# Batch norm in another order, and the start and end of a head attention regrouped over banks and engines

## The diff under test

In batch norm, a buffer is loaded again once it is transposed, ScalarE copies two of four transposed tiles, and the reciprocal root of the token variance is taken for each half image instead of once for all 64 columns at the end. The constants of the block attention are loaded within batch norm, those of the head attention within the block attention; a tile `shared` that lives through all stages holds them, and earlier the input images and four gather buffers. In the head attention, the weights are transposed through six banks, the fills of the first image alternate between two banks, the first kept head's weights have a load and a scaling of their own, and the value projections stand between the score tiles. For the last image, residual and output copies go to ScalarE, each normalisation and every other row's finish to VectorE, and the output transposes use two other banks. In the loop, some fills change their steps, and of two in a step the first stands ahead of the scores.

```diff
+        shared = sb(whole, "shared", [4, CORNERS * C])
...
+        head_consts = {"w_t": part[0].rearrange("p (w o c) -> p w o c", w=3, o=CH),
+                       "w_r": part[1].rearrange("p (o h) -> p o h", o=CH), "b_r": part[2],
+                       "b_v": part[3].rearrange("p (o q) -> p o q", o=CH),
+                       "slot_ids": part[4].rearrange("p (s h) -> p s h", s=KEPT),
+                       "head_ids": part[5].rearrange("p (s h) -> p s h", s=KEPT),
+                       "before": part[6].rearrange("p (a b) -> p a b", a=HEADS),
+                       "rows": part[7].rearrange("p (r c) -> p r c", r=3)}
+        b_quarters = part[8].rearrange("p (i o w) -> p i o w", i=P // HD, o=CH)
+        head_loaded = sem("e_head_loaded")
...
             @block.sync
             def _(sp):
+                def turn(n, u, first):
+                    if not first:
+                        sp.wait_ge(transposed, GROUP * (2 * n + u - 1))
+                    sp.dma_start(x_in[u][:], x_img[n, :, :, u * WIDE:(u + 1) * WIDE]).then_inc(x_loaded[u], 16)
                 sp.dma_start(gamma[:], io["gamma"]).then_inc(consts, 16)
                 sp.dma_start(beta[:], io["beta"]).then_inc(consts, 16)
-                with sp.Fori(0, BATCH) as n:
+                for u in range(2):
+                    turn(0, u, True)
+                for tile, name in block_consts:
+                    sp.dma_start(tile[:], io[name]).then_inc(block_loaded, 16)
+                with sp.Fori(1, BATCH) as n:
                     for u in range(2):
-                        sp.wait_ge(x_free, 2 * n + u + 1)
-                        sp.dma_start(x_in[u][:], x_img[n, :, :, u * WIDE:(u + 1) * WIDE]).then_inc(x_loaded[u], 16)
+                        turn(n, u, False)
+                def root(n, u):
+                    group = bass.ds(TILES * n + GROUP * u, GROUP)
+                    pool.wait_ge(token_var, 2 * n + u + 1)
+                    nc.gpsimd.tensor_tensor(token_rstd[:, group], tvar[:, group], neg_half[:, 0:GROUP],
+                                            ALU.pow).then_inc(token_done, 1)
+                def turn(n, u, first):
+                    pool.wait_ge(act_ready, 2 * n + u + 1)
+                    pool.wait_ge(x_loaded[u], 16 * (n + 1))
+                    nc.gpsimd.tensor_tensor(x_in[u][:], x_in[u][:], act_out[u][:], ALU.add).then_inc(summed, 1)
+                    if not first:
+                        root(n - 1, u)
...
-                pool.wait_ge(token_var, 1)
-                nc.gpsimd.tensor_tensor(token_rstd[:], tvar[:], neg_half[:], ALU.pow).then_inc(token_done, 1)
+                halves(pool, turn)
+                for u in range(2):
+                    root(LAST, u)
+                def turn(n, u, first):
+                    c = Chain(dve, lchain, 3 * (2 * n + u))
+                    for i in range(GROUP // 2, GROUP):
+                        count = TILES * n + u * GROUP + i
+                        dve.wait_ge(transposed, count + 1)
+                        tile = tps[u * GROUP + i][:, 0:C]
+                        nc.vector.tensor_copy(y[:, bass.ds(count, 1)].rearrange("p n o q -> p (n o q)"), tile)
+                        last = nc.vector.bn_stats(tst[:, i], tile)
+                    c.step(last)
+                    dve.sem_inc(measured, 1)
+                    dve.wait_ge(copied, 2 * n + u + 3)
+                    dve.nop(nofuse=True)
+                    for i in range(GROUP // 2):
+                        tile = y[:, bass.ds(TILES * n + u * GROUP + i, 1)].rearrange("p n o q -> p (n o q)")
+                        last = nc.vector.bn_stats(tst[:, i], tile)
+                    c.step(last, apart=True)
+                    for i in range(GROUP):
+                        last = nc.vector.bn_aggr(tmv[:, i], tst[:, i])
+                    c.step(last)
+                    group = bass.ds(TILES * n + u * GROUP, GROUP)
+                    nc.vector.tensor_copy(token_stats[:, group], tmv[:])
+                    nc.vector.tensor_scalar(tvar[:, group], tmv[:, :, 1], 1e-5, None, ALU.add).then_inc(token_var, 1)
...
+                def copies(n, u):
+                    for i in range(GROUP // 2):
+                        count = TILES * n + u * GROUP + i
+                        act.wait_ge(transposed, count + 1)
+                        act.nop(nofuse=True)
+                        last = nc.scalar.activation(y[:, bass.ds(count, 1)].rearrange("p n o q -> p (n o q)"),
+                                                    tps[u * GROUP + i][:, 0:C], ACT.Copy)
+                    last.then_inc(copied, 1)
+                gelu(0, 0)
+                gelu(0, 1)
+                copies(0, 0)
+                with act.Fori(1, BATCH) as n:
+                    gelu(n, 0)
+                    copies(n - 1, 1)
+                    gelu(n, 1)
+                    copies(n, 0)
+                copies(LAST, 1)
-                    for u in range(2):
-                        pe.wait_ge(summed, 2 * n + u + 3)
-                        for i in range(GROUP):
-                            count = TILES * n + u * GROUP + i
-                            pe.wait_ge(tps_free, count + 1)
-                            for o in range(CH):
-                                last = nc.tensor.transpose(tps[u * GROUP + i][:, o * P:(o + 1) * P],
-                                                           x_in[u][:, o, i * P:(i + 1) * P], ident[:])
-                            last.then_inc(transposed, 1)
+                def turn(n, u, first):
+                    pe.wait_ge(summed, 2 * n + u + 3)
+                    pe.wait_ge(measured, 2 * n + u + 1)
+                    pe.wait_ge(copied, 2 * n + u + 1)
+                    for i in range(GROUP):
+                        for o in range(CH):
+                            last = nc.tensor.transpose(tps[u * GROUP + i][:, o * P:(o + 1) * P],
+                                                       x_in[u][:, o, i * P:(i + 1) * P], ident[:])
+                        last.then_inc(transposed, 1)
...
             def _(sp):
-                sp.dma_start(w_qkv[:], io["w_qkv"]).then_inc(consts, 16)
-                sp.dma_start(w_proj[:], io["w_proj"]).then_inc(consts, 16)
-                sp.dma_start(rot_a[:], io["rot_cos"]).then_inc(consts, 16)
-                sp.dma_start(rot_b[:], io["rot_sin"]).then_inc(consts, 16)
-                sp.dma_start(w_ln[:], io["w_ln"]).then_inc(consts, 16)
-                sp.dma_start(causal[:], io["causal"]).then_inc(consts, 16)
+                for name, tile in head_consts.items():
+                    sp.dma_start(tile[:], io[name]).then_inc(head_loaded, 16)
+                for q in range(P // HD):
+                    sp.dma_start(b_quarters[HD * q:HD * (q + 1)],
+                                 io["b_qk"].rearrange("(i d) o w -> d i o w", d=HD)).then_inc(head_loaded, 16)
...
-    H_STEPS = [(0, 1), (0, 2), (0, 2), (0, 3), (0, 3), (0, 4), (0, 4), (0, 5)]
-    MEAN_STEPS = [(0, 6), (0, 7), (1, 1)]
-    LOGIT_STEP = (1, 2)
-    ROUTER_STEPS = [(1, 3), (1, 4), (1, 5), (1, 6)]
-    V_STEPS = [(3, 5), (4, 5), (5, 1), (5, 3)]
+    H_STEPS = [(0, 0), (0, 1), (0, 2), (0, 2), (0, 3), (0, 4), (0, 4), (0, 5)]
+    MEAN_STEPS = [(0, 6), (0, 7), (1, 3)]
+    LOGIT_STEP = (1, 4)
+    ROUTER_STEPS = [(1, 5), (1, 6), (1, 7), (2, 3)]
+    V_STEPS = [(4, 0), (5, 0), (5, 1), (5, 3)]
     def fills(s, c, tail, prep):
         out = []
-        if c == 5 and (s + 1 < KEPT or prep):
-            out.append(("row", s + 1))
         if tail and c in (1, 3) and 1 <= s <= 4:
             out.append(("out", 2 * (s - 1) + c // 3))
...
+        if c == 5 and (s + 1 < KEPT or prep):
+            out.append(("row", s + 1))
...
-    FIRST = ([("wt", i) for i in range(9)] + [("bvt", 0)] + [("h", t) for t in range(TILES)] + [("logit", 0), ("x", 0)]
-             + [("v", k) for k in range(TILES // 2)] + [("x", 1), ("row", 0), ("x", 2)])
-    FINAL = [("out", 0), ("out", 1)]
-    for k in range(2, TILES):
-        FINAL += [("turned", k - 2), ("out", k)]
-    FINAL += [("turned", TILES - 2), ("turned", TILES - 1)]
+    FIRST = ([("h", t) for t in range(TILES)] + [("logit", 0), ("x", 0), ("x", 1)]
+             + [("v", k) for k in range(TILES // 2)] + [("row", 0), ("x", 2)])
+    FINAL = [("out", k) for k in range(TILES)]
...
+        spare = [b_s[0][:], b_s[1][:]] + [b_next[f][:, HALF * i:HALF * (i + 1)] for f in range(2) for i in range(2)]
...
-                        sp.dma_start(w_kept[u][:, s:s + 1], w_all[:, bass.ds(at, 1)]).then_inc(w_loaded, 16)
+                        alone = isinstance(n, int) and n == 0 and s == 0
+                        sp.dma_start(w_kept[u][:, s:s + 1], w_all[:, bass.ds(at, 1)]).then_inc(
+                            first_loaded if alone else w_loaded, 16)
...
-                for q in range(4):
-                    sp.dma_start(b_quarters[HD * q:HD * (q + 1)],
```

(220 more changed lines are left out.)

163 lines of the change are left out of this document (72 added, 91 removed).

## The program it belongs to

```python
x = x + gelu(batch_norm(deform_conv(group_norm(x))))   # gelu of the error function
t = to_tokens(x)                                       # 8 x 1024 tokens x 384
t = t + block_attention(layernorm(t))                  # 64 blocks of 128 tokens, 12 heads, causal
h = layernorm(t)

# head attention, for each image
logits = h.mean(axis=1) @ Wr + br
top_idx = top_k(logits, 6)                             # 6 of 12 heads are kept
m = hard + logits - logits                             # 1 for a kept head, 0 for the others
q, k, v = ((h @ W + b) * m for W, b in (q, k, v))      # 12 heads of 32
ctx = softmax(q @ k.T / sqrt(32)) @ v
z = layernorm(ctx @ Wo + bo + h) * ln_g + ln_b
out = from_tokens(t + z)
```

## The kernel as it stood

| what | value |
|---|---|
| median of 3 runs | 3857.49 us (3842.32 to 3862.11) |
| profiled execution | 3876.09 us, span 3874.2 us |
| PE / PEld busy | 88% / 50% |
| DVE / ACT / POOL busy | 71% / 58% / 37% |
| mean granted TensorE clock | 0.923 of full speed |

### Profiler output for the unedited kernel

How to read it: one execution, slowest core, us unless ns; L and a number is a source line. 1 busy time by engine, 2 the same in 40 slices (tenths; PEclk the granted TensorE clock), 3 DMA queues, 4 the chain that set the end, 5 groups by cost and what they waited for, 6 DMA issues and landing times. The chain is left out here.

```text
span 3874.2 us, 65115 instructions
## 1 busy us (share of the span) xinstructions
PE 3394.2 (88%) x17998; PEld 1954.8 (50%) x17998; DVE 2754.6 (71%) x5166; ACT 2243.2 (58%) x5328; POOL 1418.2 (37%) x1498
## 2 busy tenths in 40 slices
PE   7979999999999999449999999658888888888885
PEld 3434444444444444238888888423443444444432
DVE  4478888888888888648888888436666667566663
ACT  3344444444444444327777777427776777777782
POOL 2144444444444443332222222110244252443446
PEclk9989999999999999669999999768998988888996
DMA  9999989899898998310000000112132222322221
GB/s 363 369 358 335 339 324 355 330 343 334 329 341 338 351 336 305 96 68 17 16 18 16 16 18 16 63 52 61 49 93 68 62 65 71 82 62 59 58 63 41
DMA packets 230568, 647.38 MB, mean 167 GB/s; under 512 B 31142, under 2 KB 127942, under 8 KB 229958
## 3 DMA queue, kind: packets, MB, share of 16 engines
q0 software_dynamic: 82944, 453.02, 31.2%
q1 hardware_dynamic: 147398, 191.91, 16.0%
HBM read 520.21 MB, written 79.18 MB: 155 GB/s over the span
## 5 line engine op out<-in xcount | busy, mean ns | idle before, releaser
L603 DVE SCALAR_TENSOR_TENSOR b_mix<-b_got,b_weight,b_mix 128x384 f32<-128x384 f32 x1728 | 1060.5, 620 | 232.1 <-ACT b_mix L626 140.2
L668 PE MATMUL b_acc<-b_sampled,b_w 128*128 128x512 f32 x2592 | 1210.9, 594 | 0.0
L559 POOL DMA_INDIRECT b_got<-corner_table,b_index x576 | 585.4, 1016 | 776.0 <-DVE b_mix L603 624.1
L1862 DVE TENSOR_REDUCE e_neg_top<-e_next 128x1 f32<-128x1024 f32 x384 | 468.8, 1223 | 242.6 <-PE e_next L2131 213.1
L668 PEld LDWEIGHTS b_acc<-b_sampled,b_w 128*128 128x128 f32 x2592 | 449.2, 191 | 347.5 <-issue 347.5
L635 ACT ACTIVATE b_sampled<-b_tps 128x384 f32<-128x384 f32 x576 | 282.1, 490 | 567.7 <-PE b_tps L686 567.7
L2008 ACT ACTIVATE e_prob<-e_s 128x512 f32<-128x512 f32 x768 | 417.0, 598 | 193.5 <-PE e_s L2143 190.7
L1993 ACT ACTIVATE e_unused<-e_next,e_neg_top 128x1024 bf16<-128x1024 f32 x384 | 429.4, 1118 | 130.2 <-DVE e_neg_top L1862 119.0
L626 ACT ACTIVATE b_mix<-b_got,b_weight 128x384 f32<-128x384 f32 x576 | 354.3, 615 | 159.1 <-ACT b_sampled L635 105.1
L686 PEld LDWEIGHTS b_tps<-ident,b_mix 128*128 128x128 f32 x1728 | 223.0, 142 | 370.3 <-issue 325.9
L2131 PE MATMUL e_next<-e_stack 96*128 96x512 f32 x768 | 316.5, 497 | 55.9 <-DMA e_stack<-e_low 30.4
(11 more groups left out here) (195 smaller groups left out, 5041.5 us busy)
## 6 DMA issues: line engine op xcount, KB each, us to landing
corner_table<-y SPq DMA_DIRECT2D x32, 1536.0 KB, 14.9
e_stack<-e_high SPq DMA_DIRECT2D x384, 64.0 KB, 2.0
a_x<-in_x SPq DMA_DIRECT2D x8, 1536.0 KB, 10.1
c_x<-in_x SPq DMA_DIRECT2D x16, 768.0 KB, 4.4
tokens<-y SPq DMA_DIRECT2D x64, 192.0 KB, 1.9
e_tok<-tokens SPq DMA_DIRECT2D x8, 1536.0 KB, 7.5
e_stack<-e_low SPq DMA_DIRECT2D x192, 64.0 KB, 2.0
e_w_t<-tokens SPq DMA_DIRECT2D x8, 1536.0 KB, 8.1
```

The costliest lines, as they stand in the source:

```text
L559: nc.gpsimd.indirect_dma_start(out=got[t % SLOTS][:], out_offset=None, in_=table[:, :], in_offset=bass.IndirectOffsetOnAxis(ap=index[g][:, ...
L603: ins = nc.vector.scalar_tensor_tensor(dst[:], src[:, q * C:(q + 1) * C], weight[g][:, q, k, i:i + 1], dst[:], ALU.mult, ALU.add)
L668: last = nc.tensor.matmul(acc[g][co][:], w_conv[:, k, ci, co * P:(co + 1) * P], sampled[s % 2][:, ci], start=(k == 0 and ci == 0), stop=(k ...
L1862: nc.vector.reduce_max(neg_top[s % 2][:, t:t + 1], b_next[t % 2][:], AX.X, negate=True).then_inc(top_ready, 1)
```

## Forecast, written ahead of the run

Three stretches were taken as not limited by TensorE, the head attention loop as nearly so. Batch norm 27, first image 41, last image 29 and loop 7 sum to 104 us: 3857 becomes 3753; predicted 3755 us, 3725 to 3790.

## Timing with the edit

The changed kernel takes 3711.79 us (median of 4 runs, 3701.4 to 3714.32) against 3859.8 us before. The profiled execution took 3714.32 us.

What follows compares the result with a forecast made beforehand.

Steps and rivals of the forecast that it cites:

- the loop's term: Head attention loop: spread fills may give 1 us in each of seven images, an uncertain 7 us.
- spread fills: Head attention loop: the fills moved to other steps, priced at perhaps 1 us an image.
- a danger: Loop: moved fills hold the bank ahead of the scores; images stretch, seven lose 122 us, time 3882 us; slower 0.02.
- Batch norm: Batch norm stage: shorter turns and a shorter path behind the last turn, less an input delay, gain 27 us.
- The root and the wait for constants: Behind batch norm's last turn: 10.6 and 11.1 us leave the path but for about 2 us, so 20 us.
- The turns: Batch norm: earlier reload and two copies off VectorE (1.1 us a turn) give 0.6 us a turn, 10 us together.
- the early constants: Batch norm: constants loaded early delay the second turn's input by some 3 us.
- First image: Start of the head attention: earlier weights and h, one head's load, and value projections between score tiles gain 41 us.
- The mean of the tokens: First image: weights pass while the image loads, eight h through two banks end near 2504, not 2532.3: 28 us.
- the load of one head ahead of the others: First image: one head's load in place of six ahead of the projection gives 8 us.
- the scores between value projections: First image: value projections placed between the score tiles give 5 us.
- Last image: Tail: set by GpSimd, which keeps roughly 6.5 us for two rows, VectorE less; falls to some 36 us, gaining 29.

## Review

### Why the prediction was wrong

The forecast was 3755 us, from 97 us for batch norm, the first image and the last image, and 7 us for the loop of the head attention; the kernel takes 3711.8 us.

**The step that failed is the loop's term: 1 us an image.** The loop fits small jobs, the fills, into its steps; a row, the transpose of an h and a value projection are such fills, all through one PSUM bank. With the loop's fills alone put back, the changed kernel took 3763.7 us, 52 us more than with them. All the rest of the change together then gave 90 to 107 us, which holds the forecast's 97, in part by luck: in the profiles its three parts missed by 7, 7 and -6 us. The kernel before with nothing but the new placement of the fills (of two in a step, the first ahead of the scores and the row last) took 0.9905 of its time (0.9887 to 0.9923), 40 us less. **The main cause of what was missed is that a row and another fill of its step no longer follow each other at the one PSUM bank.** In six images before, TensorE waited 27 us behind a row alone (19.5 us ahead of a value projection, 7.4 us ahead of an h) until VectorE gave the bank back. Now the first fill of a step stands ahead of the scores and the row comes last, so that VectorE empties the bank during the scores. With this placement alone the projection's wait fell from 19.5 to 8.0 us, and all idle time of TensorE in these images from 131 to 116. Pairs of h gained nothing: an h behind an h waited 15 us before and no less after. In the changed kernel part of the wait moved on to the row, which waits 24 us in place of 7; its idle time is 110 us. That the placement gains is shown by the run; how much of it is wait and how much is clock is not. Images 1 to 6 fell from 941 to 888 us in the profiles, and with the placement alone to 894, but the profiled execution before was 13 to 16 us slower than its median.

**The wrong part of the edit was priced.** The forecast spoke of "spread fills", the moved steps; the place of a fill ahead of the scores stood in it only as a danger, which would stretch each image from 157.5 to 175 us. With the old tables of steps and the new placement the kernel took 3714.9 us, the same as with both. The tables are another way round the same wait: with the old placement, moving the value projections by one line gave 25 us. The two gains do not add up.

**The loop's waits were not read.** The forecast took the loop, where TensorE is busy 86% of the time, as nearly full, and no wait of the loop stands in it. The trace before showed 131 us of idle time in six images and, in the list of waits, which pairs of lines made them; each of the two rows that meet a projection costs 1.3 to 1.7 us of wait, and behind it 7 of 12 projections ran at half clock, 3.4 to 3.9 us against 2.25. The Trainium skill, Perfetto Trace Analysis, section Matmuls, says that independent matmul groups should rotate through different PSUM banks so that one's evacuation overlaps the next one's matmuls. The trace agrees that such overlap is worth having: here no bank was added in the loop, other matmuls stand between two fills, and the projection's wait fell from 19.5 to 8.0 us.

**The clock takes part, but giving it back does not gain the time.** The granted clock over six images rose from 0.90 to 0.93, and TensorE's busy time fell by 32 us; both are too large by what the profiled execution before was slow. With zero matmuls in the waits behind the rows the clock rose to 0.93 as well, and the time did not move (0.9995, 0.9983 to 1.0006). Over whole executions the mean clock was 0.931 with these matmuls and 0.932 with the placement alone, and the placement was 34 us faster. Longer zero matmuls, which made the next fill 0.86 us later at 21 rows, cost 14 to 16 us: what lies behind these rows reaches the end almost one for one. The clock given back is worth an estimated 13 us at most there: 6 us by which the shorter zero matmuls were longer than the waits, and 7 us of the interval.

**Batch norm: 34 us in place of 27.** The root and the wait for constants left the path: 34.5 us from the start of the last sum to the block attention's first layer norm became 14.7, so 20 us, as forecast. The turns fell from 6.48 to 5.44 us, 16 us in place of 10, by a term that the forecast did not have. VectorE lost not 1.1 us a turn but about 2: a copy of 8 columns took 1163 ns on the mean before and 246 ns after. The first sum began 1.5 us later behind the stage's first load than before, where the forecast had put 3 us for the early constants.

**First image: 48 us in place of 41, each term in its direction.** The mean of the tokens begins 30 us sooner (28), the load of one head ahead of the others gives 9 us (8), and the scores between value projections the remaining 9 us (5), 2.6 of which are a projection that now runs in 2.78 us instead of 5.35.

**Last image: right in direction, 23 us in place of 29.** The limit passed on to VectorE, which the forecast put below GpSimd. It is busy 28.0 of 43.5 us: it has the residual sum, the statistics and the normalisation of all rows and the finish of every other one, whose product takes 1234 ns there against about 990 ns on GpSimd before. In the chain that ended last two rows take 8.3 us, and two later ones 6.9; 2.9 and 1.6 us of that are TensorE's output matmuls, which wait for VectorE to give the bank back. The forecast had 6.5 us for two rows, on GpSimd alone.

### What to carry to other kernels

Where an engine in order serves several producers through one buffer, look in its waits for pairs that meet back to back, and put independent work that is there anyway between them: reordering within a step gave 40 us of 3863 (30 to 44) without a bank, an engine or a byte more. Price each part of a large edit from its own stretch; the stretch that looks full (TensorE at 86%) can hide 131 us of waits in 941. Filling an idle stretch to hold the clock up is not the same as removing the wait, and a run that fills it helps to tell the two apart. Before a clock is compared between two profiles, see how far each profiled execution lies from the median of its kernel: here one was 13 to 16 us off, a third of the gain in question.

### What the runs showed of the hardware

A small copy on VectorE can be held until an operation of GpSimd ends. In batch norm of the kernel before (timeline, start and us):

```profile
1629.59 3.41 POOL L752 TENSOR_TENSOR c_x<-c_x,c_act 128x1536 f32<-128x1536 f32 x1 [4.76 <-DMA c_x<-in_x]
...
1630.57 2.46 DVE L786 COPY token_stats<-c_tmv 128x8 f32 x1
...
1638.75 0.17 DVE L786 COPY token_stats<-c_tmv 128x8 f32 x1
```

The copy that starts inside GpSimd's sum ends with it, at 1633.0 us, after 2.46 us; the one that starts while GpSimd is idle takes 0.17 us. Of the 16 copies 7 start inside a sum, and all end within 0.04 us of its end; the other 9 take 0.17 us. The change did not aim at this; its copies mostly start outside the sums or close to their ends, and the mean fell from 1163 to 246 ns. The Trainium skill, SBUF — State Buffer, section "SBUF: two separate sides", describes a port pair that VectorE and GpSimd share as an exclusive lock, held for a whole instruction; the rows of the sums agree with it, though no run here varied it alone. Not every operation held a copy: after the change one began at 1638.11 us, inside GpSimd's root of 4 columns (1637.96 to 1638.98 us), and took 0.17 us.

TensorE's half clock was not a matter of the last wait alone. In six images of the kernel before, 7 of the 12 value projections behind a row took 3.4 to 3.9 us, behind waits of 1.60 to 1.74 us, and the other 5 took 2.2 us, behind waits of 1.30 to 1.74 us. With these waits filled by zero matmuls all 12 took 2.2 us. In one of the slow cases the clock had been at half already from 3177 to 3180 us, after waits of 1.16 and 0.63 us, was back at full at 3181, and was at half again from 3184 to 3187 us, behind the wait of 1.74 us.
